# Message sums of a graph network by fp32 products on 64-column halves, with the rows of Q gathered by plain copies

## What was changed

The message sums read `m2` as it is, in fp32, and no high and low parts are made. A window's one-hot matrix has 64 columns instead of 128; per tile there are two products, one for each half of the 512 features, whose outputs go to PSUM partitions 0 to 63 and 64 to 127. Their place in TensorE's step moves from behind `second` of tile 3 to before that of tile 2. Q's rows are gathered by plain indirect copies into a buffer `Gq` of their own, and VectorE adds them to P's rows (`rows_added`), between `x2_of` of tiles 2 and 3. `first` waits for that addition. Block 0 and the closing dummy gather still accumulate by DMA. The window is evacuated as 128x256 and added to `agg_dram` as 64 rows.

```diff
-        m_hi, m_lo = sb("m_hi", [P, TE * D], F32R, ctx), sb("m_lo", [P, TE * D], F32R, ctx)
+        Gq = sb("Gq", [P, 2, TE * D], F32, ctx)
-        oh_winr = sb("oh_winr", [P, 2, TE, P], F32R, ctx)
+        oh_rows = sb("oh_rows", [P, 2, TE, HC], F32, ctx)
...
             def gather_q(b):
-                if 1 <= b.k < NB + 1:
+                if b.k == NB:
                     for c in range(TE):
                         wait(p_in[b.slot][c], b.slot_count(16))
-                        gather(g, G, idx_all, q_dram, b.slot, c, b.k % NB * (2 * TE) + TE + c, q_in[b.slot], compute_op=ALU.add)
+                        gather(g, G, idx_all, q_dram, b.slot, c, TE + c, q_in[b.slot], compute_op=ALU.add)
+                elif 1 <= b.k < NB:
+                    if b.k >= 2:
+                        wait(g_ready, b.at(-2).count(2))
+                    for c in range(TE):
+                        gather(g, Gq, idx_all, q_dram, b.slot, c, b.k * (2 * TE) + TE + c, q_in[b.slot])
...
-                    g.dma_start(agg_dram[bass.ds(row, W), :], agg_sb[0:W, b.slot, :], accum_op=ALU.add).then_inc(agg_summed, 16)
+                    g.dma_start(agg_dram[bass.ds(row, HC), :].rearrange("w (j d) -> j w d", j=2), agg_sb[:, b.slot, :],
+                                accum_op=ALU.add).then_inc(agg_summed, 16)
...
+            def rows_added(b):
+
+                if b.real():
+                    dve_.wait_ge(q_in[b.slot], b.slot_count(16 * TE))
+                    if b.it2 is None and b.k == 0:
+                        dve_.sem_inc(g_ready, 2)
+                    else:
+                        for half in range(2):
+                            c = half_of(half)
+                            for i in range(TE // 2):
+                                dve_.wait_ge(p_in[b.slot][half * (TE // 2) + i], b.slot_count(16))
+                            v.tensor_tensor(G[:, b.slot, c], G[:, b.slot, c], Gq[:, b.slot, c], ALU.add).then_inc(g_ready, 1)
...
-                    v.tensor_scalar(oh_winr[:, b.slot, e, :], iota_src[:, 0:P], relT[:, e, i], None, ALU.is_equal).then_inc(
+                    v.tensor_scalar(oh_rows[:, b.slot, e, :], iota_src[:, 0:HC], winT[:, e, i], None, ALU.is_equal).then_inc(
...
-                    v.tensor_copy(agg_sb[:, b.slot, :], ps_agg[:, :]).then_inc(agg_evac, 1)
+                    v.tensor_copy(agg_sb[:, b.slot, :], ps_agg[:, 0:HD]).then_inc(agg_evac, 1)
...
             def step(s):                                  # VectorE
                 low(s, 0)
                 low(s, 1)
                 messages(s.at(-2), 0)
                 messages(s.at(-2), 1)
-                message_high(s.at(-2), 0)
-                message_high(s.at(-2), 1)
...
-                message_low(s.at(-2), 0)
                 x2_of(s, 1)
                 h1_of(s.at(1), 0)
                 h1_of(s.at(1), 1)
                 x2_of(s, 2)
-                message_low(s.at(-2), 1)
+                rows_added(s.at(2))
                 x2_of(s, 3)
...
             def first(b):                                 # TensorE
-                    pe.wait_ge(q_in[b.slot], b.slot_count(16 * TE))
+                    if b.it2 is None and b.k == 0:
+                        pe.wait_ge(q_in[b.slot], b.slot_count(16 * TE))
+                    else:
+                        pe.wait_ge(g_ready, b.count(2))
...
             def sums(b):
-                    pe.wait_ge(mlo_ready, b.count(2))
+                    pe.wait_ge(m2_ready, b.count(2))
...
-                        for i, m in enumerate((m_hi, m_lo)):
-                            last = t.matmul(ps_agg[:, :], oh_winr[:, b.slot, k, :], m[:, cols(k)], start=(k == 0 and i == 0),
-                                            stop=(k == b.tiles() - 1 and i == 1))
+                        for j in range(2):
+                            last = t.matmul(ps_agg[j * HC:(j + 1) * HC, 0:HD], oh_rows[:, b.slot, k, :], m2[:, b.slot, k * D + j * HD:k * D + (j + 1) * HD],
+                                            start=(k == 0), stop=(k == b.tiles() - 1))
...
             def step(s):                                  # TensorE
                 second(s, 1)
+                sums(s.at(-2))
                 second(s, 2)
                 second(s, 3)
-                sums(s.at(-2))
```

More of the change, by code:

```diff
@@ L33 @@
 WQ = W * NQ
+HC, HD = P // 2, D // 2
 MAXPASS = -(-N // W)
@@ L37 @@
 assert all(i * PER_W >> 16 == i // W for i in range(N))
-assert WQ <= P <= NC and NP <= NQ * NC
+assert WQ <= P <= NC and NP <= NQ * NC and W <= HC
 EXACT = 4096
@@ L189, in gnn @@
             oh_src = sb("oh_src", [P, 2, TE, NC], F16, edges)
-            agg_sb = sb("agg_sb", [P, 2, D], F32, edges)
+            agg_sb = sb("agg_sb", [P, 2, HD], F32, edges)
             relT = sb("relT", [P, TE, NB], F32, edges)
@@ L207, in gnn @@
             prepare_programs, prepared = prepare(nc, sb, pb, prep_sem, ident, eps_col, half_pi, relT, srcT, qT, idx_all, base_f, base_i, npass, iota_src,
-                    X, w_raw, agg_sb[:, 0, :], h1, wA_hi, wA_lo, w3_hi, w3_lo, wc_hi, wc_lo, b2, b3, x, src, dst, w0a, w0b, w0c, b01, w02, b02, w03, b03,
+                    X, w_raw, agg_sb[:, :, :].rearrange("p u d -> p (u d)"), h1, wA_hi, wA_lo, w3_hi, w3_lo, wc_hi, wc_lo, b2, b3, x, src, dst, w0a, w0b, w0c, b01, w02, b02, w03, b03,
                     p_dram, q_dram, z0_dram, xT_dram, agg_dram, adj_dram, zero_out, zero_agg, p_in, q_in, eaT, ea_raw, ea_in, x2)
@@ L562, in edge_phase @@
         m2 = sb("m2", [P, 2, TE * D], F32, ctx)
-        m_hi, m_lo = sb("m_hi", [P, TE * D], F32R, ctx), sb("m_lo", [P, TE * D], F32R, ctx)
-        inv, keyT = sb("inv", [P, TE, NB], F32, ctx), sb("keyT", [P, TE, NB], F32, ctx)
+        winT, keyT = sb("winT", [P, TE, NB], F32, ctx), sb("keyT", [P, TE, NB], F32, ctx)
         oh_win = sb("oh_win", [P, 2, TE, P], F16, ctx)
-        oh_winr = sb("oh_winr", [P, 2, TE, P], F32R, ctx)
+        oh_rows = sb("oh_rows", [P, 2, TE, HC], F32, ctx)
         load_table = sb("load_table", [1, 1], F32, ctx)
@@ L573, in edge_phase @@
         (x2_evac, dve, pre_ready, sig1, atan1, t1_ready, h1_ready, hi_ready, lo_ready, x2_ready, sig2, atan2, t2_ready,
-         m2_ready, mhi_ready, mlo_ready, oh_ready, adj_ready, adj_evac, agg_ready, agg_evac, ea_hi, ea_ready,
-         shifted, turn, pass_free, key_ready, zx_out, zx_ready) = [
+         m2_ready, oh_ready, adj_ready, adj_evac, agg_ready, agg_evac, ea_hi, ea_ready,
+         shifted, turn, pass_free, key_ready, zx_out, zx_ready, g_ready) = [
             edge_sem("edge_" + n) for n in (
                 "x2_evac", "dve", "pre_ready", "sig1", "atan1", "t1_ready", "h1_ready", "hi_ready", "lo_ready", "x2_ready",
-                "sig2", "atan2", "t2_ready", "m2_ready", "mhi_ready", "mlo_ready", "oh_ready", "adj_ready", "adj_evac",
+                "sig2", "atan2", "t2_ready", "m2_ready", "oh_ready", "adj_ready", "adj_evac",
                 "agg_ready", "agg_evac", "ea_hi", "ea_ready", "shifted", "turn",
-                "pass_free", "key_ready", "zx_out", "zx_ready")]
+                "pass_free", "key_ready", "zx_out", "zx_ready", "g_ready")]
         xT_in = [edge_sem(f"edge_xT_in{r}") for r in range(ZE)]
@@ L639, in edges_sync @@
             sp.wait_ge(pre_ready, n * (NB * KD))
-            for c in range(TE):
-                sp.wait_ge(p_in[1][c], n * (NB // 2 * 16) + 16)
+            for u in range(2):
+                for c in range(TE):
+                    sp.wait_ge(p_in[u][c], n * (NB // 2 * 16) + 16)
             sp.dma_start(raw[1], by_slices(w03[D:2 * D, :])).then_inc(w3b_in, 16)
@@ L728, in keys @@
             v.tensor_copy(base_i[:, :], base_f[:, :]).then_inc(shifted, 1)
-            v.tensor_scalar(inv[:, :, :], relT[:, :, :], float(W), None, ALU.is_ge).then_inc(dve, 1)
+            v.tensor_scalar(winT[:, :, :], relT[:, :, :], float(W), None, ALU.is_ge).then_inc(dve, 1)
             dve_.wait_ge(dve, p * 6 + 3)
-            v.scalar_tensor_tensor(inv[:, :, :], relT[:, :, :], 0.0, inv[:, :, :], ALU.is_lt, ALU.add).then_inc(dve, 1)
+            v.scalar_tensor_tensor(winT[:, :, :], relT[:, :, :], 0.0, winT[:, :, :], ALU.is_lt, ALU.add).then_inc(dve, 1)
             dve_.wait_ge(dve, p * 6 + 4)
-            v.scalar_tensor_tensor(keyT[:, :, :], inv[:, :, :], FAR, relT[:, :, :], ALU.mult, ALU.add).then_inc(dve, 1)
+            v.scalar_tensor_tensor(winT[:, :, :], winT[:, :, :], FAR, relT[:, :, :], ALU.mult, ALU.add).then_inc(dve, 1)
             dve_.wait_ge(dve, p * 6 + 5)
-            v.scalar_tensor_tensor(keyT[:, :, :], qT[:, :, :], float(W), keyT[:, :, :], ALU.mult, ALU.add).then_inc(dve, 1)
+            v.scalar_tensor_tensor(keyT[:, :, :], qT[:, :, :], float(W), winT[:, :, :], ALU.mult, ALU.add).then_inc(dve, 1)
             dve_.wait_ge(dve, p * 6 + 6)
@@ L776, in x2_of @@
                         parts_stored(dve_)
+                    if c == 0 and b.at(-2).real():
+                        dve_.wait_ge(m2_ready, b.at(-2).count(2))
```

(17 more changed lines are left out.)

## The program it belongs to

```python
# x [1250, 512]; 21250 edges src -> dst, sorted by dst; edge_attr [21250, 64]
edge_feat = concat([x[src], x[dst], edge_attr])
h = mish(edge_feat @ W1 + b1)                 # [21250, 512]
messages = mish(h @ W2 + b2)
agg = segment_sum(messages, dst)              # [1250, 512]
u = mish(concat([x, agg]) @ W3 + b3)
x = layernorm(x + layernorm(x + u @ W4 + b4))
...                                           # three more graph layers
```

## The kernel as it stood

| | us |
|---|---|
| median of three runs | 1296.75 |
| profiled execution, span | 1300.4 |
| TensorE busy in the span | 1235.7 (95%) |
| VectorE busy | 1018.8 (78%) |
| ScalarE busy | 852.0 (66%) |
| GpSimd busy | 668.0 (51%) |
| stretch 450 to 600 us (steady edge loop): TensorE, VectorE, ScalarE, GpSimd busy | 150.0, 145.9, 142.1, 120.5 of 150 |
| one 128x1024 VectorE product or subtraction, mean | 1.21 to 1.22 |
| one 128x1024 VectorE cast to fp32r (`m_hi`), mean | 0.69 |

### Its profile

How to read it: one execution, slowest core, us unless ns; L and a number is a source line. 1 busy time by engine, 2 the same in 40 slices (tenths; PEclk the granted TensorE clock), 3 DMA queues, 4 the chain that set the end, 5 groups by cost and what they waited for, 6 DMA issues and landing times. The chain is left out here.

```text
span 1300.4 us, 19267 instructions
## 1 busy us (share of the span) xinstructions
PE 1235.7 (95%) x6012; PEld 981.3 (75%) x6012; DVE 1018.8 (78%) x1799; ACT 852.0 (66%) x772; POOL 668.0 (51%) x482
## 2 busy tenths in 40 slices
PE   6997999999999999999999999988799987999998
PEld 5775777777777777777777777767587776888886
DVE  3426899999999999999999999876776258757444
ACT  2307999999999999999999999848432102312210
POOL 0057778787788778888888888244400000111000
PEclk8998999999999999999999999989899997999999
DMA  9998877877877788776777887796100620000001
GB/s 291 326 327 179 160 150 160 164 150 145 148 157 156 151 161 163 151 146 139 157 155 156 163 153 145 189 356 263 61 1 1 224 66 1 17 2 2 1 26 56
DMA packets 107195, 182.54 MB, mean 140 GB/s; under 512 B 34994, under 2 KB 44512, under 8 KB 106872
## 3 DMA queue, kind: packets, MB, share of 16 engines
q0 software_dynamic: 70704, 105.14, 42.2%
q1 hardware_dynamic: 29336, 64.35, 14.5%
q10 hardware_dynamic: 7088, 12.20, 2.9%
HBM read 140.68 MB, written 40.78 MB: 140 GB/s over the span
## 5 line engine op out<-in xcount | busy, mean ns | idle before, releaser
L230 POOL DMA_INDIRECT w_raw<-q_dram,idx_all x172 | 336.8, 1958 | 61.5 <-issue 48.0
L1082 PE MATMUL ps_x<-wA_hi,hT_hi 128*128 128x512 f32 x668 | 275.0, 412 | 1.3 <-DVE hT_lo L769 1.3
L1082 PE MATMUL ps_x<-wA_hi,hT_lo 128*128 128x512 f32 x668 | 263.8, 395 | 0.0
L1082 PE MATMUL ps_x<-wA_lo,hT_hi 128*128 128x512 f32 x668 | 263.7, 395 | 0.0
L230 POOL DMA_INDIRECT w_raw<-p_dram,idx_all x176 | 180.0, 1023 | 120.3 <-DMA q_dram<-x 61.8
L1082 PEld LDWEIGHTS ps_x<-wA_hi,hT_hi 128*128 128x128 f32 x668 | 125.3, 188 | 46.8 <-issue 16.4
L1082 PEld LDWEIGHTS ps_x<-wA_hi,hT_lo 128*128 128x128 f32 x668 | 125.2, 187 | 30.7
L1082 PEld LDWEIGHTS ps_x<-wA_lo,hT_hi 128*128 128x128 f32 x668 | 125.3, 188 | 26.6
L778 DVE TENSOR_TENSOR x<-ps_x,b 128x512 f32<-128x512 f32 x167 | 113.8, 682 | 26.1 <-PE ps_x L1082 26.1
L1770 POOL TENSOR_TENSOR tmp_n<-X,gam 128x512 f32<-128x512 f32 x10 | 13.9, 1394 | 228.4 <-DVE t_be L1855 183.6
L762 DVE TENSOR_TENSOR h<-ps_x,h 128x1024 f32<-128x1024 f32 x84 | 98.2, 1207 | 4.1 <-ACT h L948 4.1
(11 more groups left out here) (270 smaller groups left out, 2797.2 us busy)
## 6 DMA issues: line engine op xcount, KB each, us to landing
ea_raw<-in_eaT SPq DMA_DIRECT2D x88, 128.0 KB, 4.7
adj_dram<-adj_sb POOLq DMA_DIRECT2D x42, 210.2 KB, 9.6
adj_dram<-agg_sb ACTq DMA_DIRECT2D x11, 640.5 KB, 13.2
U_lo<-adj_dram SPq DMA_DIRECT2D x10, 640.0 KB, 9.5
adjT_dram<-adjT_sb SPq DMA_DIRECT2D x10, 640.0 KB, 9.8
adjT_rest<-adjT_dram SPq DMA_DIRECT2D x7, 640.0 KB, 9.6
w_raw_g<-in_w SPq DMA_DIRECT2D x4, 1024.0 KB, 7.8
agg_dram<-agg_sb POOLq DMA_DIRECT2D x42, 84.0 KB, 3.7
```

The source lines that it names most:

```text
L230: g.indirect_dma_start(G[:, slot, c * D:(c + 1) * D], None, rows, bass.IndirectOffsetOnAxis(ap=idx_all[:, i:i + 1], axis=0), **op).then_in ...
L1082: last = t.matmul(ps_x2[c % 2][:, :], h[:, b.slot, e], w[:, k, :], start=(k == 0 and i == 0), stop=(k == KD - 1 and i == 2))
```

## Forecast, written ahead of the run

The prediction took TensorE to set the 17.34 us edge step, with VectorE and ScalarE close behind. Some 0.5 us more per step over 42 blocks (+20 us) and about -3 us at the end gave 1316 us, range 1298 to 1378.

## Measured

Change in run time: +4.3%.

The changed kernel takes 1354.86 us at the median (1352.23 to 1355.23), the kernel before 1297.1 us beside it; the ratio is 1.0429, with a 95% interval of 1.0402 to 1.0455. By the medians it is slower by 57.8 us, about three times the 19 us that were forecast.

A forecast was written before the change was run, and what follows sets the result against it.

The forecast's parts named there:

- The fp32 sums cost about 2 us if the two column halves overlap, else 3.4 us or more: TensorE's message sums per block: column halves expected to overlap, about 2 us, nothing won against 1.87 us of fp32r products.
- The slow case: Message sums on TensorE: halves do not overlap, sums 3.4 us or more, steps 19.2 us, near 1375 us; one in five.
- The guess by analogy with the paired 64-row products: TensorE's sums: a pair of 64-row products lasts 0.39 us like one full product, so the column halves should overlap too.
- The price without overlap: TensorE's sums: 16 records of 256 columns per block, 0.21 to 0.26 us each, 3.4 to 4.2 us one after another.
- VectorE's additions stand in a tight place: Edge loop, between third and fourth x2 evacuations: two additions, 2.3 to 2.4 us, lengthen a step by some 0.5 us.
- a loop of 17.7 us through ScalarE: Edge loop: 12.79 us to the sine's second half, then h1, third evacuation, additions and fourth evacuation, about 17.7 us.
- the 15.8 us: Edge loop through TensorE, which waits for the additions: everything but the sums, 15.8 us; with the sums 17.8 us.
- Behind the last block the splits fall out of the chain, about -3 us: End of the edge part: the high and low part splits leave the chain after the last block, about -3 us.
- Faster indirect gathers are off this path: Edge loop: plain gathers of Q's rows are faster, but not on the path that sets the step; no size given.
- Way to the other side, 1288 us: Edge loop: additions find an earlier gap, TensorE keeps pace with sums under 1.87 us, shorter end, 1288 us; faster 0.13.

## Review

### Why the prediction was half right: the loop was found, the store at the end was missed

The measured outcome, 1354.9 against 1297.1 us (ratio 1.0429), has two causes of about equal size: VectorE's additions stand where TensorE has to wait for them, block after block, and the sums of a block are written to memory in a form whose stores land late, which costs once, behind the last block. The forecast of 1316 us had only the first.

**The place of VectorE's additions.** Adding Q's rows to P's takes about 2.3 us of VectorE, between the third and the fourth evacuation of x2 (the copies of the second layer's products out of PSUM, one for each of a block's four tiles), and TensorE may not transpose the rows (the turning) before. That lies on a loop of TensorE's third product, evacuation, additions, turning, products, sums. The step grew from 17.34 to 18.10 us. With the additions moved ahead of the second evacuation, nothing else changed, the step was 17.53 us and the kernel took 1329.3 us; with no additions at all (Q accumulated by the DMA as before) the step was 17.54 us too, and the time 1332.9 us. With the message sums put back behind TensorE's fourth product, where they give it work while VectorE adds, the step was 17.67 us and the time 1331.9 us.

**The form of the window's store.** The window of sums went to memory as 2 x 64 rows of 1 KB instead of 42 rows of 2 KB. The accumulating store then took 9.5 instead of 3.7 us at the median and up to 19 us; the last four, which wait for one another, were 12 to 20 us apart instead of about 8, and from the last turning to the start of the node layer, the next stage, it took 79.1 us instead of 52.9. With the 42-row store put back alone, the kernel took 1332.6 us; with 64 rows of 2 KB, the same bytes as in the slow form, 1333.7 us. With additions early and 42 rows together it took 1304.7 us, 0.5% above the kernel before. What in the form makes the store slow, the shorter rows, their order or the 128 partitions, stays open.

Point by point:

- *The fp32 sums cost about 2 us if the two column halves overlap, else 3.4 us or more.* They overlap: the 16 records begin in pairs, 0.007 us apart within a pair, and take 1.88 us, against 1.87 us of eight fp32r products. The slow case, one in five, did not come. The guess by analogy with the paired 64-row products held. The price without overlap rests on a misreading that did no harm by luck: 0.21 us for a record of 128 columns was read in a stretch where the granted clock was 0.50, and was taken for 256 columns in a loop where it is 1.00. There the pairs of 256 columns start 0.216 us apart, so 16 records one after another would be about 3.5 us, an estimate.
- *Not in the sum: the switch into the 64-column form and out of it.* The last start before the sums and their first are 0.33 us apart, the starts behind them 0.32 and 0.34 us, where full products follow at 0.233 us. From the last product before the sums to the second one behind them it is 0.2 us more than ten such starts. TensorE keeps that even with everything else out of its way: its step is then 17.53 us instead of 17.34, which over 37 steps makes 7 us, enough for the 5 us that stay with both causes gone. The Trainium skill, TensorEngine Tiling (Array Packing), Key Properties, says that changing the tiling mode drains the engine. The trace agrees in that the starts at each change come 0.1 us late; the 64-row products of the kernel before, whose neighbours start 0.32 to 0.34 us apart, show the same.
- *VectorE's additions stand in a tight place, a loop of 17.7 us through ScalarE and of 17.8 us through TensorE.* Right in kind. The first was measured once the second was out of the way: 17.67 us with the sums behind the fourth product. The second was mis-sized by 0.3 us: 18.10 us. The sums took 1.88 us of it as expected, so all but the sums took 16.2 us where 15.8 was put down. The handover from VectorE's addition to TensorE (0.14 us from its end to the turning) and the switches of form (0.2 us) would make most of that; of what the 15.8 us was made is not on record. Over 37 steps the loop cost +28 us, where about 20 us was forecast for 42.
- *Behind the last block the splits fall out of the chain, about -3 us.* This step failed, and it made the forecast too low. It looked at what the change takes away at the end and not at what it puts there: the new form of the window's store, which stands in the diff, was priced nowhere. In place of -3 us the end grew by 26 us. With the 42-row store put back, the end was 53.9 us while the step stayed at 18.10 us, so in the loop, where a store has a step of 18 us to land, its form costs nothing; behind the last block four of them follow in a chain.
- *The sum.* The terms, +20 us in the loop and -3 us at the end, give 1314 us from 1296.75; the 1316 us put down is 2 us more, and nothing hangs on it.
- *Faster indirect gathers are off this path.* Right: a Q gather took 1.1 instead of 2.0 us of GpSimd and the DMA share fell from about 0.8 to 0.6, and neither moved the loop: its step was 17.53 us with plain gathers and early additions, and 17.54 us with accumulating gathers and no additions.
- *Way to the other side, 1288 us: the additions find a gap, and TensorE keeps the pace with shorter sums.* The gap exists (VectorE idles 1.5 us before it adds up layer 1, and moved ahead of the second evacuation the additions hold up nothing), but the change did not use it; and even then the step is 17.53 us, not under 17.34.

The clock can have its part in the end only, since it is 1.00 in the steady loop of both kernels: TensorE was nearly idle from 880 to 890 us and its granted clock was 0.50 (the lower of its two levels, 1.2 GHz) in the stretch from 890 to 911 us. The kernel before had a shorter stretch at 0.50 there, from 854 to 864 us. With the 42-row store the clock from 880 to 890 us was 1.00. How much of the 26 us the lower clock makes was not measured by itself; from the fourth last store to the load of the sums it took 55.1 us instead of 30.8, which covers 24 of the 26.

### What to carry to other kernels

Work moved from a loaded engine to one with slack is only free where that engine has its slack: ask between which two waits of the busiest engine the new instruction stands, and try it one place earlier. When the layout of a result changes, price its store as well, by the number and size of its pieces, and look for it at the end of a loop, where stores that nobody noticed in the loop stand one behind the other. A piece of work on the busiest engine can cover the time that it waits for a neighbour, as the sums did behind the fourth product, so moving it can cost time though the work stays the same.

### What the runs showed of the hardware

- Two fp32 products with 64 output columns each, placed on PSUM partitions 0 to 63 and 64 to 127, run at the same time though each leaves two records: 8 products of 256 columns in 1.88 us at clock 1.00, their records beginning in pairs 0.007 us apart, a pair every 0.216 us.
- An accumulating store of 128 KB took 3.7 us as 64 rows of 2 KB from 64 partitions, and 9.5 us as 2 x 64 rows of 1 KB from 128 partitions, with some 890 to 900 more packets under 512 B per store and 1.5 instead of 0.97 us of GpSimd to issue. The Trainium skill, DMA: Bandwidth & Descriptors, Specifications, gives 512 B as the least transfer at full rate and a read-modify-write below; the runs agree that the form with many packets under 512 B is slow, but show nothing of the mechanism.
- Gathering 4 x 128 rows of Q plainly instead of accumulating them lowered the DMA share of the steady loop from about 0.8 to 0.6, at about the same rate (154 and 147 to 152 GB/s).
- Going from full 128x128 products to products with 64 output columns and back cost TensorE 0.2 us net (starts 0.32 to 0.34 us apart instead of 0.233); going from fp32r products to fp32 transposes of the full form cost nothing (0.231 us).
